# One layer of attention and mixture of experts: six of eight sequences through their two chosen experts only, in tiles of 256 rows

## The edit

The first six sequences (NS = 6, 3,072 tokens, 6,144 pairs of token and expert) no longer go through all experts. During attention each sequence's two choices are ranked, a running count by expert gives each pair a row in a DRAM table of eight lists, and GpSimd writes the normed rows there (132 floats: 128 values and the pair's number) with indirect DMAs, eight for each sequence, after SyncE has filled the lists with zeros. After attention 31 tiles of 256 rows are worked, each of one expert: SyncE loads the rows from an address held in a register, TensorE transposes them, `tile_hidden` and `tile_second` compute that expert's y without combine weights, and GpSimd scatters y to DRAM by the pair's number, two indirect DMAs for each tile. The last two sequences keep the dense stage (16 units instead of 64). Between those units the six sequences' rows come back by token: their x1 plus the two y's with their weights, and the second norm. The diff, cut to its core:

```diff
+    NS = B - 2
+    CAP = NS * S
+    TILE = 256
+    NTILE = (2 * NS * S + NE * (TILE - 1)) // TILE
+    ROWS = NE * CAP + (NTILE - 2 * NS * S // TILE) * TILE
+    RW = D + 4
+    ID = 65536
+    XB, YB = 6, 8
     LAG = 4
...
+    lists = nc.dram_tensor("lists", [ROWS, RW], F32).ap()
+    x1_dram = nc.dram_tensor("x1_scratch", [NS * S, D], F32).ap()
+    y_dram = nc.dram_tensor("y_scratch", [2 * NS * S, D], F32).ap()
...
+            def clear_lists(b):
+                if b == 0:
+                    sp.wait_ge(s["tables_set"], 3)
+                wait(sp, s["filled"], fills(b) if b else 0)
+                for e in range(NE):
+                    clear(e * CAP + b * S, S, s["filled"])
+            def store_x1(b):
+                sp.wait_ge(s["x1_done"], TT * (b + 1))
+                sp.dma_start(x1_dram[b * S:(b + 1) * S].rearrange("(t p) d -> p t d", p=P), x1_tok).then_inc(s["x1_stored"], DMA)
+            def load_rows(g):
+                if g == 0:
+                    sp.wait_ge(s["tr_done"], 1)
+                    sp.wait_ge(s["scattered"], DMA * 2 * TT * NS)
+                    sp.wait_ge(s["filled"], fills(NS))
+                    sp.wait_ge(s["logit_done"], NS)
+                _, rows = nc.values_load_multi_w_load_instructions(
+                    tile_row[0:1, 4 * g:4 * g + 4], engines=[sp.engine], min_val=0, max_val=ROWS - TILE,
+                    skip_runtime_bounds_check_because="a tile's first row is at most ROWS - TILE for any choice of experts")
+                for i in range(4 * g, min(4 * g + 4, NTILE)):
+                    wait(sp, s["xtT_done"], i - XB + 1)
+                    wait(sp, s["y_place_done"], i - XB + 1)
+                    sp.dma_start(x_in[i % XB], lists[bass.ds(rows[i - 4 * g], TILE), :].rearrange("(p b) d -> p b d", p=P)
+                                 ).then_inc(rows_in[i % XB], DMA)
 
             load_x(0)
             load_w(0)
...
+            def load_by_token(b):
+                x1_back, y_first, y_second, _ = by_token[b % 2]
+                if b == 0:
+                    sp.wait_ge(s["wo_done"], N)
+                    for j in range(YB):
+                        sp.wait_ge(y_sent[j], DMA * 2 * len(range(j, NTILE, YB)))
+                    sp.wait_ge(s["x1_stored"], DMA * NS)
+                wait(sp, s["fin_sum"], TT * (b - 1))
+                for i, (target, source) in enumerate(((y_first, y_dram[b * S:(b + 1) * S]), (x1_back, x1_dram[b * S:(b + 1) * S]),
+                                                      (y_second, y_dram[(NS + b) * S:(NS + b + 1) * S]))):
+                    sp.dma_start(target, source.rearrange("(t p) d -> p t d", p=P)).then_inc(fin_in[b % 2], DMA)
...
+            def number_rows(b, slot):
+                if slot == 0:
+                    pool.wait_ge(s["tables_set"], 15)
+                wait(pool, s["scattered"], DMA * TT * (2 * b + slot))
+                nc.gpsimd.tensor_scalar(x1_rows[:, :, D], token_no[:], 1.0, float((slot * NS + b) * S), ALU.mult, ALU.add
+                                        ).then_inc(s["ids_done"], 1)
+            def scatter_rows(b, slot, blocks):
+                pool.wait_ge(s["ids_done"], 2 * b + slot + 1)
+                pool.wait_ge(s["x1_done"], TT * (b + 1))
+                pool.wait_ge(s["place_done"], b + 1)
+                pool.wait_ge(s["filled"], fills(b + 1) if b else DMA * NE)
+                for t in blocks:
+                    nc.gpsimd.indirect_dma_start(lists[:, :], bass.IndirectOffsetOnAxis(ap=place[:, b, slot, t:t + 1], axis=0),
+                                                 x1_rows[:, t, :], None).then_inc(s["scattered"], DMA)
...
+            def y_places(i):
+                pool.wait_ge(rows_in[i % XB], DMA * (i // XB + 1))
+                wait(pool, y_sent[i % YB], DMA * 2 * (i // YB))
+                nc.gpsimd.tensor_scalar(y_place[:, i % YB, :], x_in[i % XB][:, :, D], 1.0, float(ID), ALU.mult, ALU.add
+                                        ).then_inc(s["y_place_done"], 1)
+            def scatter_y(i):
+                pool.wait_ge(s["y_place_done"], i + 1)
+                pool.wait_ge(s["y_ready"], i + 1)
+                for r in range(2):
+                    nc.gpsimd.indirect_dma_start(y_dram[:, :], bass.IndirectOffsetOnAxis(ap=y_place[:, i % YB, r:r + 1], axis=0),
+                                                 y_rows[i % YB][:, r, :], None, bounds_check=2 * NS * S - 1, oob_is_err=False
+                                                 ).then_inc(y_sent[i % YB], DMA)
...
+            def count_before(b):
+                pe.wait_ge(s["sel_done"], b + 1)
+                pe.wait_ge(s["pair_done"], b + 1)
+                out = psum[:, ROW, 256:256 + (TT + 1) * NE]
+                nc.tensor.matmul(out, lower[:], sel[:].rearrange("p t e -> p (t e)"), start=True, stop=False)
+                for t in range(TT):
+                    mm = nc.tensor.matmul(out[:, (t + 1) * NE:].rearrange("p (r e) -> p r e", e=NE), ones_r[:],
...
+            def tile_rows(i):
+                pe.wait_ge(rows_in[i % XB], DMA * (i // XB + 1))
+                wait(pe, s["xt_lo"], i - 1)
+                if i == 0:
+                    pe.wait_ge(s["max_done"], TT * N)
+                if i == 1:
+                    pe.wait_ge(s["z_out"], N)
+                for r in range(2):
+                    mm = nc.tensor.transpose(psum[:, TX[i % 2], r * P:(r + 1) * P], x_in[i % XB][:, r, 0:D],
+                                             ident[:])
+                mm.then_inc(s["xtT_done"], 1)
 
             transpose_x(0)
...
+            def tile_hidden(i):
+                if i == 0:
+                    pe.wait_ge(s["exp_done"], TT * N)
+                if i == 2:
+                    pe.wait_ge(s["cT_out"], 1)
+                pe.wait_ge(s["xt_hi"], i + 1)
+                pe.wait_ge(s["xt_lo"], i + 1)
+                pe.wait_ge(s["w1_copied"], i + 1)
+                wait(pe, s["gt_lo_done"], i - 2)
+                w = w1_now[i % 3].rearrange("p (a f) -> p a f", a=2)
+                for f in range(FC):
+                    cols = slice(f * P, (f + 1) * P)
+                    mm = product(psum[:, TH[i % 3], f * TILE:(f + 1) * TILE], [w[:, part, cols] for part in range(2)],
+                                 [xt[i % 2][:, part, :] for part in range(2)])
+                mm.then_inc(s["th_done"], 1)
+            def tile_second(i, expert):
+                if i == 1:
+                    pe.wait_ge(s["acc_done"], N - LAG)
+                pe.wait_ge(s["gt_hi_done"], i + 1)
+                pe.wait_ge(s["gt_lo_done"], i + 1)
+                wait(pe, s["y_ready"], i - 1)
+                for r in range(2):
+                    tok = slice(r * P, (r + 1) * P)
+                    at = 2 * r * D
+                    for f in range(FC):
+                        nc.tensor.matmul(psum[:, TY[i % 2], at:at + 2 * D], gt_hi[i % 3][:, f, tok],
+                                         w2_tab[:, bass.ds(expert, 1), f, :, :].rearrange("p o a d -> p (o a d)"),
+                                         start=(f == 0), stop=False)
+                    for f in range(FC):
+                        mm = nc.tensor.matmul(psum[:, TY[i % 2], at:at + D], gt_lo[i % 3][:, f, tok],
+                                              w2_tab[:, bass.ds(expert, 1), f, 0, :].rearrange("p o d -> p (o d)"),
+                                              start=False, stop=(f == FC - 1))
+                mm.then_inc(s["ty_done"], 1)
+            tile_hidden(0)
+            tile_rows(1)
+            tile_rows(2)
+            tile_hidden(1)
+            project_out(N - 4, M)
...
+            for i in range(NTILE):
+                if i + 3 < NTILE:
+                    tile_rows(i + 3)
+                if i + 2 < NTILE:
+                    tile_hidden(i + 2)
+                if i in WO_AT:
+                    project_out(WO_AT[i], M)
+                if i % 4 == 0:
+                    _, experts = nc.values_load_multi_w_load_instructions(
+                        tile_expert[0:1, i:i + 4], engines=[pe.engine], min_val=0, max_val=NE - 1,
+                        skip_runtime_bounds_check_because="the tiles' experts are at most NE - 1 for any choice")
+                tile_second(i, experts[i % 4])
...
+            def xt_part(i):
+                act.wait_ge(s["xtT_done"], i + 1)
+                wait(act, s["th_done"], i - 1)
+                nc.scalar.activation(xt[i % 2][:, 0, :], psum[:, TX[i % 2], 0:TILE], ACT.Copy
+                                     ).then_inc(s["xt_hi"], 1)
+            def w1_part(i, expert):
+                wait(act, s["th_done"], i - 2)
+                nc.scalar.activation(w1_now[i % 3], w1_tab[:, bass.ds(expert, 1), :, :].rearrange("p o a f -> p (o a f)"),
+                                     ACT.Copy).then_inc(s["w1_copied"], 1)
...
+            def tile_silu(i):
+                act.wait_ge(s["th_done"], i + 1)
+                h = psum[:, TH[i % 3], :]
```

(213 more changed lines are left out.)

448 lines of the change are left out of this document (297 added, 151 removed).

## What the kernel has to compute

```python
def attn(x):                       # x: 8 x 512 x 128
    q, k, v = (einsum('bsd,hdk->bhsk', x, w) for w in (w_q, w_k, w_v))
    weights = softmax(einsum('bhqk,bhmk->bhqm', q, k) / 8)
    z = einsum('bhqm,bhmk->bhqk', weights, v)      # heads side by side: 1024
    return x + z @ w_o
def ffn(x):
    top_logits, top_idx = top_k(x @ gate_w, 2)
    combine = sum(one_hot(top_idx, 8) * softmax(top_logits)[..., None], axis=-2)
    h = silu(einsum('bsd,edf->ebsf', x, w1))
    return einsum('ebsd,bse->bsd', einsum('ebsf,efd->ebsd', h, w2), combine)
x = layernorm(x + attn(x))
return layernorm(x + ffn(x))
```

## Where the time went without the edit

| | |
|---|---|
| time, median of 3 (lowest to highest) | 1053.12 us (1052.87 to 1054.69) |
| the profiled execution: time; span in the trace | 1054.08 us; 1052.3 us |
| PE busy over the span | 1006.0 us (96%) |
| PEld, DVE, ACT, POOL busy | 60%, 69%, 59%, 76% |
| bytes that the DMA queues moved | 43.14 MB |
| chain that ended last | PE 59%, POOL 25%, issue 7%, DVE 5%, ACT 3% |

### Its profile

The page is one execution under the profiler, slowest core; times in us unless marked ns, Lnnn a source line. Parts: engine busy times, 40 slices in busy tenths (PEclk is TensorE's granted clock), DMA queues, the critical chain, the costliest instruction groups (busy, mean ns, idle before and its releaser), DMA issues.

```text
span 1052.3 us, 16309 instructions
## 1 busy us (share of the span) xinstructions
PE 1006.0 (96%) x5888; PEld 636.5 (60%) x5888; DVE 727.4 (69%) x1006; ACT 621.1 (59%) x820; POOL 804.5 (76%) x451
## 2 busy tenths in 40 slices
PE   5999999999999999999999999999999978999996
PEld 3655555565565556555555555565556456788884
DVE  5676667777777777777777777777777544666564
ACT  3665555655565556555655655565556465767673
POOL 1588887777777777777777777777777886899996
PEclk9999999999999999999999999999999999999998
DMA  5011110010001000100010001000000242334320
GB/s 100 21 41 41 41 31 21 21 31 21 21 21 31 21 22 21 32 21 21 21 31 22 21 21 32 21 21 21 21 21 22 66 125 68 103 100 117 105 81 21
DMA packets 37600, 43.14 MB, mean 41 GB/s; under 512 B 8785, under 2 KB 21073, under 8 KB 37521
## 3 DMA queue, kind: packets, MB, share of 16 engines
q1 hardware_dynamic: 37520, 42.09, 15.2%
HBM read 23.07 MB, written 2.23 MB: 24 GB/s over the span
## 4 chain that ended last, share of the span: by engine, by line
PE 59%; POOL 25%; issue 7%; DVE 5%; ACT 3%; DMA 1%; POOLq 0%; SPq 0%; DVEq 0%; ACTq 0%
PE psum L443 14%; PE psum L475 14%; POOL probs_sum L288 10%; PE psum L125 6%; PE psum L412 5%; PE psum L126 5%; PE psum L127 5%; PE psum L446 4%; POOL q_pair L339 4%; POOL k_pair L339 4%; POOL g_extra L339 4%; PE psum L488 3%; DVE sums L855 2%; ACT probs L677 1%; POOL zT_lo L299 1%
## 5 line engine op out<-in xcount | busy, mean ns | idle before, releaser
L839 DVE TENSOR_REDUCE neg_max<-psum 128x2 f32<-128x1024 f32 x256 | 298.5, 1217 | 133.1 <-PE psum L412 132.0
L288 POOL TENSOR_TENSOR probs_sum<-probs_sum,probs 128x1024 f32<-128x1024 f32 x128 | 303.8, 2373 | 18.9 <-POOL probs_sum L288 0.9
L677 ACT ACTIVATE probs<-psum 128x1024 f32<-128x1024 f32 x256 | 257.2, 1025 | 77.4 <-PE psum L446 73.5
L475 PE MATMUL psum<-probs,v 128*64 128x512 f32 x1024 | 233.8, 598 | 0.2 <-ACT probs L677 0.2
L443 PE MATMUL psum<-q_pair,k_pair 64*128 64x512 f32 x1536 | 230.5, 403 | 1.8 <-ACT v L668 0.9
L299 POOL TENSOR_TENSOR zT_lo<-z_raw,zT_hi 128x512 fp32r<-128x512 f32 x64 | 82.7, 1291 | 159.8 <-ACT zT_hi L695 159.8
L288 POOL TENSOR_TENSOR probs_sum<-probs 128x1024 f32<-128x1024 f32 x64 | 153.8, 2404 | 33.7 <-ACT probs L677 33.5
L443 PEld LDWEIGHTS psum<-q_pair,k_pair 64*128 64x128 f32 x1536 | 137.3, 184 | 56.6 <-ACT probs L677 35.7
L684 ACT ACTIVATE z_raw<-psum 128x512 f32<-128x512 f32 x64 | 38.3, 598 | 185.0 <-PE psum L475 185.0
L475 PEld LDWEIGHTS psum<-probs,v 128*64 128x64 f32 x1024 | 67.8, 136 | 121.2 <-issue 118.1
L986 DVE TENSOR_TENSOR probs<-psum,probs 128x1024 f32<-128x1024 f32 x64 | 78.2, 1222 | 61.6 <-ACT psum L771 61.6
(11 more groups left out here) (119 smaller groups left out, 1479.8 us busy)
## 6 DMA issues: line engine op xcount, KB each, us to landing
recip<-sums SPq DMA_DIRECT2D x64, 256.0 KB, 3.5
probs<-c_scratch SPq DMA_DIRECT2D x64, 256.0 KB, 3.3
stage<-L_attn_x_dram SPq DMA_DIRECT2D x8, 256.0 KB, 2.9
stage<-L_ffn_w_dram SPq DMA_DIRECT2D x4, 512.0 KB, 4.2
out_dram<-probs SPq DMA_DIRECT2D x8, 256.0 KB, 2.8
probs<-L_attn_w_q_dram SPq DMA_DIRECT2D x1, 512.0 KB, 5.1
probs<-L_attn_w_k_dram SPq DMA_DIRECT2D x1, 512.0 KB, 6.9
probs<-L_attn_w_v_dram SPq DMA_DIRECT2D x1, 512.0 KB, 7.4
```

The source lines that it names most:

```text
L288: nc.gpsimd.tensor_tensor(probs_sum[j][:], left, probs[j][:, :, c, :], ALU.add).then_inc(s["added"], 1)
L475: mm = nc.tensor.matmul(psum[h * DK:(h + 1) * DK, Z, :], v[:, n // 2 % 2, c, j, h, :], probs[j][:, h, c, :], start=(c == 0), stop=(c == TT ...
L677: nc.scalar.activation(probs[n % 2][:, :, c, :], psum[:, SCORE_BANKS[c]:SCORE_BANKS[c] + 2, :], ACT.Exp).then_inc(s["exp_done"], 1)
L839: nc.vector.tensor_reduce(peaks[:, :, t], psum[:, bank:bank + 2, :], AX.X, ALU.max, negate=True).then_inc(s["max_done"], 1)
```

## Measured

New time over old: 0.9852, so faster.

The kernel after takes 1037.78 us, the median of 4 runs (1037.2 to 1038.74); before, on the same chip, 1053.11 us. The ratio is 0.9852, 95% interval 0.9835 to 0.9869: 15 us (1.5%) faster, where 36 were forecast.

A forecast was written before the change was run, and what follows sets the result against it. TensorE was taken as busiest in the old last stage, GpSimd or ScalarE as pace of the tiles. 1053 - 150 (units) + 99 (tiles) + 10 (return, drain) + 5 (attention) = 1017 us, 8 times in 10 between 975 and 1060.

The forecast's parts named there:

- the price of a removed unit: Last 210 us, after attention: 3.1 us for each dense unit, so removing 48 of 64 saves about 150 us.
- The tiles: Between attention and the dense units: 31 added tiles at about 3.2 us each, paced by GpSimd or ScalarE, 99 us.
- The return by token and the draining of the scatters: Return in the 16 dense units on ScalarE and VectorE, some 5 us; draining scatters before it, about 5 us more.
- Attention: During attention: places by row delay TensorE through small VectorE operations, 48 scatters fit GpSimd's slack; 5 us charged.
- The other side: Indirect DMA holds GpSimd 2 us: tiles about 4.5 us each, attention about 20 us later, about 1075 us; slower had chance 0.20.

## Afterwards

### Why the prediction was right about the direction and wrong about the size

**The main cause of the outcome.** The change takes 48 dense units away, which is worth 131 us, and puts 115 us in their place; 15 us are left. The 131 are measured: the old kernel with 16 of its 64 units took 922.91 us against 1054.2. The 115 are the difference of two traces, the changed kernel's span of 1036.3 us and 921.1 us of the old one with 16 units: attention ends 15.7 us later, 101.4 us more lie between attention and the dense units, these take 6.2 us less (TensorE's waits for the last sequence's attention now fall among the tiles), and the tail after them is 4.3 us longer. Of the 115, GpSimd's 110 indirect DMAs are 35 us: without them (the tiles then working on rows of zeros, and the return by token reading other rows of the same size) the changed kernel took 1003.32 us instead of 1037.78; the spans are 1001.3 and 1036.3.

**The step that failed: the price of a removed unit.** The prediction divided a window of 190 us by the 61 units in it, got 3.1 us a unit and so 150 us for 48. That window begins 10 us before the first unit's gating (850.1 us) and holds the first units, among which TensorE works on the last sequence's output projection, norm and router and waits for them. That time belongs to that sequence, not to the units, and stays when units go: the first 20 units of before hold 14.6 us of it (TensorE was idle for 6.6), and 14.3 us were still there when only 16 units were left. In the last 43 units of before a unit takes 2.74 us (12 matmuls of 0.23 us, not of the 0.26 that the prediction got), and the removal measured 2.74 each. This error alone is 19 of the 21 us between forecast and result.

**The cost of what was added: right in sum, wrong in its parts.** Forecast were 99 us of tiles, 10 for the return by token and the drained scatters, 5 in attention: 114 against the 115 measured.

- The tiles: 3.2 us each was forecast, with GpSimd or ScalarE as the pace and a little over 1 us for an indirect DMA. The stage, from attention's last product to GpSimd's first low part of the dense units, took 111.7 us. An indirect DMA measured 0.99 us of GpSimd and 0.30 us to the next, 1.27 from start to start, so GpSimd needs 2.7 us a tile, while TensorE needs 1.84 where it does not wait. That GpSimd sets the end of the stage is shown: with the y scatters left out the stage is 14.7 us shorter and TensorE's wait of 8.09 us for GpSimd's backlog is gone. That it sets all of it is not: without scatters the stage still takes 97.0 us. Only 12 tiles had their y done in its first 57 us, among the last sequence's remaining work and with a granted clock of 0.84 between 860 and 915 us; the prediction had neither, and its product of 31 and 3.2 covers this by luck and not by reason. How much each of those waits and the clock cost was not tried.
- The return by token and the draining of the scatters: 10 us forecast. The draining shows as TensorE's wait of 8.09 us, most of it inside the stage above. The return was expected on ScalarE and VectorE, but in the trace it is GpSimd that TensorE waits for: each returned sequence gives GpSimd four small operations, 1.6 us in all, between its low parts of 2.4 us. The 16 dense units took 49.2 us, 8.1 more than 15 distances of 2.74 us; GpSimd was busy for 44.4 of them, and without any indirect DMA TensorE still waited 5.9 us for its low parts there. What the return costs by itself was not tried.
- Attention: 5 us forecast, 15.1 measured. The prediction saw that 48 scatters must fit into GpSimd's slack, and counted the slack as an average (302 of 400 us busy). The units differ: in the shorter of two, 11.2 us long, GpSimd's own work is 9.7 us (three sums of 2.4 us and two operations of 1.3), so two scatters of 1.27 us came 1.0 us too long, and TensorE waited for the low part of z, 10.4 us in 11 such units. With one scatter in the shorter units and three in the longer ones (13.6 and 14.0 us), the kernel took 1026.94 us and these waits were 0.4 us. The other new wait, 3.6 us once, is for the tile tables on VectorE; the prediction had looked for it at the places by row, after which a unit grew by 0.1 us (14.12 to 14.22).
- The tail: nothing was forecast. GpSimd closes the program with a drain (its sequencer's last operation, which the end of the program waits for); it took 10.13 us instead of 1.11, and ended 5.3 us after the last output had landed. With 48 indirect DMAs it took 5.07 us, with none 1.12.

**The other side.** The way to a slower kernel was an indirect DMA of 2 us. The condition was not met: it held GpSimd for half of that.

The Trainium skill, "DMA: Bandwidth & Descriptors", section "Anatomy of one DMA — SWDGE (gpsimd) path", gives a DMA issued by GpSimd a fixed cost of about 2.0 us and calls the making of descriptors small in it. The first agrees with the trace (2.2 us from issue to landing for the y scatters); the second does not for scatters of 128 rows, 0.97 us each on GpSimd, and here that part set the time, not the landing. The Trainium skill, "Perfetto Trace Analysis", section "DMA Instruction — SWDGE (GPSIMD)", says that the profiler's span of such an instruction ends when the descriptors are made and not when data has moved; this agrees with 0.97 us beside 2.2.

### What to carry to other kernels

Price a removed unit by the distance between units in the steady part of its stage, and ask of every wait in the window whether it belongs to the unit or to something that stays; the surest way is to run the old kernel with fewer units. Price added work on a nearly full engine against the slack of the very stretch in which it is issued, not against an average: the same 48 DMAs cost attention 13.7 us or 2.3. And count indirect DMAs three times: for GpSimd's own time, for what queues behind them on GpSimd, and for the drain at the end of the program.

### What the runs showed of the hardware that was not expected

GpSimd's drain at the end of the program grows by 0.082 us for each indirect DMA that the program issued, even those issued 200 us and more before: 1.12, 5.07 and 10.13 us for 0, 48 and 110 of them, each of 128 rows. Where there were 48, the last was issued at 809.6 us, and the drain began at 1010.1. An indirect DMA of 128 rows cost GpSimd the same whether the rows had 528 bytes (0.98 us median, lists) or 512 (0.97, y), with 0.30 us before the next.

In the changed kernel TensorE went on with the dense units at the lower of its two levels: before the wait of 8.09 us its 512-column matmuls start 0.23 us apart (960.34 and 960.57 us); after it they start 0.43 us apart (972.82 and 973.25 us in its timeline; granted clock 0.65 over 972.8 to 976.9 us, 0.55 over 973 to 976), which is 1.2 GHz, and from 976.90 us on 0.23 us apart (granted clock 1.00 until 987 us), which is 2.4 GHz.
